# Selector products on 128 rows instead of 32, and another place in the queue for W2 and the grids

**Trace summary.** How to read it: one execution, slowest core, us unless ns; L and a number is a source line. 1 busy time by engine, 2 the same in 40 slices (tenths; PEclk the granted TensorE clock), 3 DMA queues, 4 the chain that set the end, 5 groups by cost and what they waited for, 6 DMA issues and landing times.

```text
span 1395.7 us, 34678 instructions
## 1 busy us (share of the span) xinstructions
PE 1319.4 (95%) x11184; PEld 1161.9 (83%) x11184; DVE 1083.7 (78%) x3799; ACT 1089.8 (78%) x3250; POOL 860.3 (62%) x979
## 2 busy tenths in 40 slices
PE   3779999999999999999999999999999999999985
PEld 3668888888888888888888888888888888888875
DVE  4677877777877778787777787777878777788758
ACT  2767888877888877788887788887778878778863
POOL 1216666766666766666676666676666667666653
PEclk8999999999999999999999999999999999999998
DMA  8665654555555456565456565545656554556510
GB/s 193 185 156 146 183 149 146 136 162 154 175 158 163 144 136 166 154 184 148 147 140 159 156 172 160 164 132 147 165 152 184 151 156 132 156 164 162 163 51 16
DMA packets 231108, 211.69 MB, mean 152 GB/s; under 512 B 29552, under 2 KB 230416, under 8 KB 230928
## 3 DMA queue, kind: packets, MB, share of 16 engines
q1 hardware_dynamic: 230448, 209.08, 53.7%
q10 hardware_dynamic: 480, 0.39, 0.2%
HBM read 150.68 MB, written 8.39 MB: 114 GB/s over the span
## 4 chain that ended last, share of the span: by engine, by line
PE 46%; POOL 16%; DVE 14%; issue 12%; ACT 8%; DMA 2%; SPq 1%; POOLq 0%; ACTq 0%; DVEq 0%
PE M L516 20%; POOL g_hl L446 8%; PE pT L559 7%; PE M L671 4%; PE pS L549 4%; PE pS L547 4%; DVE bias L1155 4%; POOL x2b L439 3%; ACT Pb L891 3%; PE pCtx L577 3%; POOL th L443 2%; DVE qk L1031 2%; POOL rs L397 2%; ACT th L930 2%; DVE th L1217 2%
## 5 line engine op out<-in xcount | busy, mean ns | idle before, releaser
L891 ACT ACTIVATE Pb<-bias,nmax 128x256 f32<-128x256 f32 x1024 | 510.8, 503 | 118.9 <-DVE nmax L1155 117.8
L1155 DVE CUSTOM_DVE_ANT_0 bias<-pS,bias 128x256 f32<-128x256 f32 x1024 | 390.3, 418 | 82.8 <-PE pS L549 74.4
L559 PE MATMUL pT<-ident,Pb 128*128 128x128 f32 x2048 | 311.1, 275 | 8.6 <-ACT PT L863 4.4
L549 PE MATMUL pS<-Ks,Qs 128*128 128x256 f32 x1024 | 304.3, 379 | 0.0
L559 PEld LDWEIGHTS pT<-ident,Pb 128*128 128x128 f32 x2048 | 235.5, 141 | 15.5 <-issue 5.9
L549 PEld LDWEIGHTS pS<-Ks,Qs 128*128 128x128 f32 x1024 | 198.7, 194 | 17.5
L547 PE MATMUL pS<-mneg,ident_b 128*128 128x512 bf16 x512 | 197.9, 386 | 12.6 <-DMA Ks<-qk 8.3
L863 ACT ACTIVATE PT<-pT 128x512 f32<-128x512 f32 x352 | 205.7, 585 | 0.0
L516 PE MATMUL M<-w_hl,g_hl 128*128 128x256 f32 x1488 | 195.9, 283 | 10.1 <-POOL g_hl L446 10.1
L516 PE MATMUL M<-hT,w_hl 128*128 128x256 f32 x1512 | 201.9, 283 | 2.5 <-DVE hT L1320 2.0
L891 ACT ACTIVATION_READ_ACCUMULATOR Pb<-bias,nmax 128x1 f32 x1024 | 196.3, 192 | 0.0
(11 more groups left out here) (220 smaller groups left out, 2351.2 us busy)
## 6 DMA issues: line engine op xcount, KB each, us to landing
bias<-fside SPq DMA_DIRECT2D x256, 512.0 KB, 4.8
Qs<-qk SPq DMA_DIRECT2D x381, 64.0 KB, 2.9
Ks<-qk SPq DMA_DIRECT2D x381, 64.0 KB, 2.9
src<-x SPq DMA_DIRECT2D x32, 256.0 KB, 5.3
out<-u SPq DMA_DIRECT2D x31, 256.0 KB, 5.2
mask_w<-mask SPq DMA_DIRECT2D x32, 64.0 KB, 4.6
PT<-W SPq DMA_DIRECT2D x1, 1024.0 KB, 8.3
grids<-B_grid SPq DMA_DIRECT2D x3, 256.0 KB, 5.5
```

What stands on the lines that cost most here:

```text
L549: last = mm(pS[n % 2][:, t, :], Qs[:, hd // 2, t * P:(t + 1) * P], Ks[:, hd, :], start=False, stop=(t == NT - 1))
L559: last = nc.tensor.transpose(pT[n % 2][:, k, t * P:(t + 1) * P], Pb[:, n % P_RING, t, k * P:(k + 1) * P], ident[:])
L891: act.activation(Pb[:, n % P_RING, t], bias[:, n // GROUP % 2, n % GROUP, t], ACT.Exp, scale=-1.0, bias=nmax[:, n, t:t + 1], accum_out=sum ...
L1155: dve.tensor_tensor_reduce(out=bias[:, n // GROUP % 2, n % GROUP, t], in0=pS[n % 2][:, t], in1=bias[:, n // GROUP % 2, n % GROUP, t], scal ...
```

**Old kernel.**

- time, median of 3 runs: 1396.49 us (1394.38 to 1397.39)
- profiled execution, its own time: 1397.45 us
- its span: 1395.7 us
- TensorE matmul (PE) busy: 1319.4 us, 95%
- TensorE weight load (PEld) busy: 1161.9 us, 83%
- VectorE (DVE) busy: 1083.7 us, 78%
- ScalarE (ACT) busy: 1089.8 us, 78%
- GpSimd (POOL) busy: 860.3 us, 62%
- granted TensorE clock, mean: 0.988
- chain that ended last: PE 46%, POOL 16%, DVE 14%, issue 12%, ACT 8%, DMA 2%

**Reference program.**

```python
# per item; 16 heads of 16, FF 1024
emb = silu(sin_emb(timestep)) @ W_ada + b_ada
scale, shift = split(emb)
x = ln(src) * (1.0 + scale) + shift
q, k, v = heads(x @ Wq + bq), heads(x @ Wk + bk), heads(x @ Wv + bv)
scores = q / 4 @ k.T + attention_bias            # 16 x 256 x 256, f32
probs = softmax(where(src_mask, -inf, scores))
x = x + ((probs @ v) @ Wo + bo)
h = ln(x) * g2 + beta2
f = x + gelu2(h @ W1 + b1) @ W2 + b2             # gelu2(x) = x * sigmoid(1.702 x)
# stencil step on f, with coefficient grids of 256 x 256
df = -(grad(A0 * f, 1) + grad(A1 * f, 2)) \
     + 0.5 * (grad2(B0 * f, 1) + grad2(B1 * f, 2) + 2 mixed terms of B2 * f)
out = maximum(f + df * dt, 0)
```

**Patch.**

`recT` and `sel` get 128 partitions instead of 32. GpSimd fills both with zeros once, in the prologue, and a new semaphore `s_pad` holds the first writers back until that is done; the writers still fill the first 32 partitions only. The two selector products, whose lines don't change (`mm(M1[:, c, :], sel[:, c, :], recT[:], ...)`), so run over 128 rows. The loads of W2 (1 MB) and of the grids and stencils (five and two of 256 KB) are taken out of the prologue's end: W2 is issued behind the third bias group of the first item, the grids and stencils behind the fourth.

```diff
-        recT = sb("recT", [2 * H, S], F32R)
-        sel = sb("sel", [2 * H, NC, P], F32R)
+        recT = sb("recT", [P, S], F32R)
+        sel = sb("sel", [P, NC, P], F32R)
...
                 sp.wait_ge(s_qhl, 2)
                 scatter(sp, 1, (0, 1))
+
+            def load_w2():
                 for q, into in enumerate(w2_raw):
                     sp.dma_start(into[:], W2[2 * q * P:2 * (q + 1) * P].rearrange("(k p) n -> p k n", p=P)).then_inc(ld_w2, 16)
 
+            def load_grids():
                 for g_, into in ((A_grid[0], gA0), (B_grid[0], gB0), (A_grid[1], gR), (B_grid[1], gC), (B_grid[2], gB2)):
                     sp.dma_start(into, tok(g_)).then_inc(ld_g, 16)
                 for m, into in enumerate(sten_raw):
...
                         if gr >= 2 and att and h == AT_SP["bias"][gr]:
                             sp.wait_ge(s_exp, i * 32 + 8 * gr - 8)
                             load_bias(i, gr)
+                            if i == 0:
+                                (load_w2, load_grids)[gr - 2]()
...
                 pool.memset(V[:], 0.0).then_inc(s_zero, 1)
+                pool.memset(recT[:].bitcast(F32), 0.0).then_inc(s_pad, 1)
+                pool.memset(sel[:].bitcast(F32), 0.0).then_inc(s_pad, 1)
                 mask_values(0, 0)
...
                         act.wait_ge(s_recT, i)
-                        act.activation(recT[:], M1[0:2 * H, 0], ACT.Copy).then_inc(s_recTs, 1)
+                        if first:
+                            act.wait_ge(s_pad, 2)
+                        act.activation(recT[0:2 * H], M1[0:2 * H, 0], ACT.Copy).then_inc(s_recTs, 1)
...
                     dve.wait_ge(ld_c, 16 * 8)
-                    link(dve.tensor_copy(sel[:].rearrange("h c p -> h (c p)"), sel_raw))
+                    dve.wait_ge(s_pad, 2)
+                    link(dve.tensor_copy(sel[0:2 * H].rearrange("h c p -> h (c p)"), sel_raw))
```

More of the change, by code:

```diff
@@ L198, in build @@
         s_v = sem("s_v"); s_vev = sem("s_vev")
-        s_mneg = sem("s_mneg")
+        s_pad = sem("s_pad"); s_mneg = sem("s_mneg")
         s_u2h = sem("s_u2h"); s_u2l = sem("s_u2l"); s_u1l = sem("s_u1l")
```

**After the run.** New time over old: 0.9935, so faster.

The changed kernel took 1387.21 us (median of 7 runs, 1382.58 to 1389.24) against 1394.81 us for the kernel before on the same chip (1394.38 to 1397.39): a ratio of 0.9935, with a 95% interval of 0.9919 to 0.9952. It is faster by 0.65%. The profiled spans are 1385.8 and 1395.7 us.

A forecast was written before the change was run, and what follows sets the result against it. It took TensorE to bound the steady part, busy for 95% of the span and on the last-ending chain for 46%. Sum: 1396.5 - 5.2 (widening) - 2.0 (start) = 1389.3 us, range 1383 to 1396 us.

The forecast's parts named there:

- That the change of row shape costs TensorE time: Selector products on TensorE: as the only matmuls on 32 rows they cost a drain where the row shape changes.
- 0.28 us was predicted: Selector products on TensorE: about 0.28 us removed in each of 31 items, 8.7 us in all.
- The 0.20 us on the way out: From the selector products to the next group: 0.43 us against 0.23 for two stencil products, the difference read as drain.
- on the way in 0.08 us: Ahead of the selector products: of the 0.52 us from the group before, say 0.08 us may be drain.
- only 0.6 of it would come through: Steady part: of the 8.7 us saved on TensorE, 0.6 was expected to come through, 5.2 us.
- The term predicted as 5.2 us: Steady part: the gain from widening the selector products, 0.6 of 8.7 us over 31 items.
- The queue: predicted 2.0 us: Start: net gain of 2.0 us from earlier bias loads, after giving back 2.2 us for late grids.
- The 4.18 us wait for the third bias group goes: Start, VectorE: the third bias group, issued at about 45 us ahead of W2 and the grids, ends its 4.18 us wait.
- VectorE then waits for the grids, by 2.2 us: Start, VectorE: the grids now follow the fourth bias group and land late, giving back 2.2 us.
- The landing had been put at 63 us: Start, load queue: fourth group issued near 52 us, then 2.3 MB land near 63 us at 213 GB/s.
- VectorE wants the grids near 60.6 us: Start, VectorE: 4.2 us earlier than before, it would want the grids near 60.6 us.
- The zero fills cost nothing: Prologue, GpSimd: the two zero fills run once while it waits for the first mask, and cost nothing.

**Why the prediction was right, and where its sizes were off.**

**The cause.** The kernel became faster because TensorE no longer leaves and re-enters the shape of 128 rows once in an item. Its two selector products, matmuls on 32 rows among matmuls on 128 rows, cost 0.34 us a visit more than the same two on 128 rows. With widening alone the kernel took 1384.5 us beside 1395.8 before, with the new queue order alone 1396.5 us.

**That the change of row shape costs TensorE time: right.** The prediction read it from the distance of starts, 0.43 us for two products where the stencil's took 0.23, and took it for a drain (TensorE finishes what it has before it goes on in another shape). With the two tiles widened to 64 rows only, the distance was 0.43 us again and the time 1394.8 us; with the two products issued twice on 32 rows the second pair added 0.24 us and not 0.43. So it is a price for each visit, the same for 32 and 64 rows and for two and four products. What TensorE does in that time no trace shows. The Trainium skill, page "TensorEngine Tiling (Array Packing)", section "Tiling Modes", under "Key Properties", says that changing the tiling mode drains TensorE. Both experiments agree with it for a change of rows: 0.34 us a visit. For a narrower shape in columns the traces are mixed, as the last section shows.

**Its size: 0.28 us was predicted, 0.34 measured.** The 0.20 us on the way out came as predicted; on the way in 0.08 us had been guessed, and 0.09 came. Left out were 0.05 us that show only behind the transposes that follow, whose distance to the next group was 0.49 us and is now 0.44.

**The step that failed: that only 0.6 of it would come through.** That was a guess beside the chain of waits, on which TensorE had 46%. All came through: the mean item went from 41.17 to 40.81 us, 0.36 us for 0.34 us saved. TensorE sets the pace of this pipeline: in the steady part it is busy for 98% of the time. The waits of TensorE hardly changed in length; they moved to an earlier time with everything else. In the item looked at it has only two. The one for GpSimd's low part of the activations was 0.34 us and is 0.33. The one for the normed x was 0.36 us and is 0.24, because the stencil products a little ahead of it had lost 0.1 us; that loss ended there. Outside that stretch every start behind the selector products' visit is 0.33 to 0.35 us earlier. The term predicted as 5.2 us measured 10.35 us over 29 of the items.

**The queue: predicted 2.0 us, measured nothing.** Three things were said of the first item, and its start differs between traces: the 32 products that fold a bias into b1 took 6.83 us in four of the six, at a granted clock of 0.50, and some 3.8 us in the kernel before and with the selector products doubled.

- *The 4.18 us wait for the third bias group goes.* It went. But it isn't always that long: with the old queue order it was 1.21 us with widening alone and 0.29 us with 64 rows, both with the slow b1 products of 6.83 us, and 3.5 us with the doubled products, where they took 3.77 us.
- *VectorE then waits for the grids, by 2.2 us.* The wait came, and was 4.45 us (4.1 with the queue order alone). The landing had been put at 63 us, from a fourth bias group issued near 52 us; it was issued at 56.2 us, and what followed it landed at 67.8 us. It was issued late because TensorE ran slower in the start: in the two traces with fast b1 products the fourth group was issued at 52.3 and 52.4 us, in the four with slow ones at 55.45 to 56.23 us, with either queue order.
- *VectorE wants the grids near 60.6 us.* It reached the wait at 63.3 us. The prediction had started from the first instruction that reads them, at 64.83 us. The wait stands ahead of that, at 63.7 us in the trace of before, so moving it by 4.2 us would have given 59.5 us. With the slow start VectorE came there only 0.4 us earlier than before.

The prediction also counted a bias group as one load of 0.5 MB, where it is two. This did no harm, since both of its counts were short by the same: 3.9 MB in 15.5 us were 254 GB/s before (not 213), and 2.9 MB in 11.6 us are 249 GB/s in the kernel after.

In one kernel with the old order, widening alone, the wait for the bias took up the slow start: the first weight load of the selector products stood at 82.23 us, where it was 82.53. In the other, with 64 rows, it stood at 83.81 us, so this doesn't hold each time. With the new order and the slow start it stood at 84.28 us (queue order alone) and 85.29 us (full change). No kernel with the new order was traced with a fast start. In time the new order alone has a ratio of 1.0007 (0.9998 to 1.0017) to the kernel before, so all of this nets to nothing that can be told from zero.

**The sum came out close by luck.** The prediction expected 7.2 us less, from 1396.5 to 1389.3 us, and the medians lie 7.6 us apart, 1394.8 and 1387.2 us. The two errors ran against each other: over 5 us too little for the steady part, over 2 us too much for the start. Most of the 2.1 us between 1389.3 and 1387.2 us is the time of the kernel before, which was 1394.8 us and not 1396.5 over more runs.

**The zero fills cost nothing: right.** The kernel with 64 rows has them, and the new waits, and none of the gain; its ratio is 0.9995 (0.9986 to 1.0004).

**What to carry to other kernels.**

Look for matmuls with fewer than 128 rows among full ones, and read the distance from start to start on TensorE, not the busy time. The excess over the same product on 128 rows, on the way in, out, and behind the next group, is what zero rows gave back here, once for each visit. Padding to 64 bought nothing, and the padding is filled once. Take the busy share from the steady part and not from the whole span: here TensorE was busy for 98% of it, and its savings and its additions passed through in full, though the chain that ended last lay on it for less than half. A load put behind others in a queue trades one wait for another: add up what stands ahead of the last one needed, from the time at which the group ahead can really be issued.

**What the runs showed of the hardware that was not expected.**

- A narrower shape in columns doesn't always show such a cost. The transposes of the reciprocals run on 128 rows and 32 columns, and in the kernel after they stand in the stream without a gap:

```profile
612.51 0.60 PE L566 MATMUL pT<-ident,Pb 128*128 128x128 f32 x4
612.95 0.38 PE L662 MATMUL M<-ident,rec 128*32 128x128 f32 x2
613.09 1.61 PE L523 MATMUL M<-w_hl,g_hl 128*128 128x256 f32 x12
```

  The distance ahead of them is 0.44 us, the usual one behind four such transposes. The context products, in four column strips, do start late: 0.53 us behind the transposes, 0.09 more than usual, as with the way into the 32 rows. No run takes the two apart.
- The start has two courses, and no change made here decides which. The 32 products of one column each, which fold a bias into b1, took 6.83 us in the traces of the full change, of widening alone, of the queue order alone and of 64 rows, with a granted clock of 0.50 between 30 and 40 us, and 3.87 and 3.77 us in those of the kernel before and of the doubled products, with 0.67. The kernel with the queue order alone has no zero fills, and the ones with widening alone and with 64 rows have the old queue order, so neither is needed for the slow course; what decides it stays open. It makes these products 3 us longer, which a wait for data behind them may or may not take up.
